# Thirteen query units ahead, halo keys later, spaced residual loads, and identity matmuls in TensorE's first waits

### Which function is being tuned?

```python
def layer(x):
    xn = layernorm(x)
    q, k, v = xn @ wq.T, xn @ wk.T, xn @ wv.T      # 16 query heads, 4 kv heads, 128 each
    mask = (kpos <= qpos) & ((kpos < 4) | (kpos >= qpos - 255))
    p = masked_softmax(q @ k.T / sqrt(128), mask)
    x = x + (p @ v).reshape(b, t, 2048) @ wo.T
    xf = layernorm(x)
    h = silu((xf @ gate_w.T) * gate_s) * ((xf @ up_w.T) * up_s)
    return x + (h @ down_w.T) * down_s
```

### What does the change do?

The halo keys of heads 0 and 1 are made one tile later; the keys of the other groups stay where they were. Thirteen query units instead of eight stand ahead of the attention, in banks 6 and 7 in turn, and the other 51 take steps 0 to 101 by halves; the first sink transpose, which writes bank 6, now also waits until unit 12 has been copied out. The four residual reads of the last quarter start one by one at later groups of the down product instead of together. TensorE gets 178 matmuls of the identity with itself (128 columns each) into bank 7, in five places before and between its first four transposes and before the first values; nobody reads their result.

```diff
--- before.py
+++ after.py
@@ -301,10 +301,12 @@
 
     def keys_at(i):
 
-        if i in (4, 5):
-            return ((0, i - 4),)
-        if i in (6, 7):
-            return ((1, i - 6),)
+        if i == 5:
+            return ((0, 0),)
+        if i == 6:
+            return ((0, 1), (1, 0))
+        if i == 7:
+            return ((1, 1),)
         if i in (8, 9):
             return ((0, i - 6), (1, i - 6))
         if 10 <= i < 18:
@@ -335,8 +337,10 @@
         kv, r = divmod(n, 16)
         return (4 * kv + r % 4, r // 4) if kv in (0, 3) else (4 * kv + r // 4, r % 4)
 
+    PRE = 13
+
     def q_bank(n):
-        return 6 + n % 2 if n < 8 else 7
+        return 6 + n % 2 if n < PRE else 7
 
     def wq_slot(head):
         return head if head < 4 else head % 2 if head < 12 else (0, 2, 3, 1)[head - 12]
@@ -351,25 +355,21 @@
 
     def q_at(n):
 
-        if n < 11:
-            return 8 + n, (0, 1)
-        if n < 101:
-            return 19 + (n - 11) // 2, ((n - 11) % 2,)
+        if n < 2 * (64 - PRE):
+            return PRE + n // 2, (n % 2,)
         return None
 
     def q_done(n):
 
-        if 1 <= n <= 11:
-            return 7 + n
-        if 13 <= n <= 101 and n % 2 == 1:
-            return 19 + (n - 13) // 2
+        if 2 <= n <= 2 * (64 - PRE) and n % 2 == 0:
+            return PRE + (n - 2) // 2
         return None
 
     def q_ready(eng, n):
-        if n < 8 and n % 2 == 0:
+        if n < PRE and n % 2 == 0:
             eng.wait_ge(v_q, n // 2 + 1)
         else:
-            eng.wait_ge(a_q, n // 2 + 1 if n < 8 else n - 3)
+            eng.wait_ge(a_q, n // 2 + 1 if n < PRE else PRE // 2 + n - PRE + 1)
 
     O_FIRST, O_IN = 103, 14
 
@@ -509,13 +509,23 @@
                               rhs=x[:, dc, :], start=(dc == 0), stop=(dc == DC - 1))
             k.then_inc(t_k, 1)
 
+        def keep_clock(times):
+            for _ in range(times):
+                pe.matmul(ph(7)[:, 0:128], lhsT=idh, rhs=idh, start=True, stop=True)
+
+        pe.wait_ge(m_idh, 16)
+        keep_clock(30)
         a_transposes(0)
+        keep_clock(45)
         a_transposes(1)
+        keep_clock(75)
         pe.wait_ge(m_wv[0], 16)
         for i in range(2):
             a_values(i, range(4))
         a_transposes(2)
+        keep_clock(20)
         a_transposes(3)
+        keep_clock(8)
         for i in range(2, 4):
             a_values(i, range(4))
         for part in range(1, 4):
@@ -537,7 +547,7 @@
             s = wq_slot(head)
             if half == 0:
                 pe.wait_ge(m_wq[s], 16 * wq_uses(head))
-                if n >= 8:
+                if n > PRE:
                     q_ready(pe, n - 1)
                 elif n >= 2:
                     q_ready(pe, n - 2)
@@ -603,6 +613,8 @@
         def sink_transpose(it):
 
             pe.wait_ge(v_sx, 2 * (it + 1))
+            if it == 0:
+                q_ready(pe, PRE - 1)
             if it >= 1:
                 pe.wait_ge(a_ao, it)
             pe.matmul(ph(6)[:, 0:128], lhsT=exs[it % 2].rearrange("p h s -> p (h s)"), rhs=idh,
@@ -625,7 +637,7 @@
             pe.matmul(ph(6), lhsT=vt[:, kv, qi + 2, :], rhs=ptb[it % 2][:, 2, :, :],
                       start=False, stop=True, skip_group_check=True).then_inc(t_pv, 1)
 
-        for n in range(8):
+        for n in range(PRE):
             q_half(n, 0)
             q_half(n, 1)
         for n in range(NSTEP):
@@ -925,7 +937,7 @@
         dve.wait_ge(m_gu, 32)
         dve.tensor_scalar_mul(us_sb, us_sb, HSCALE).then_inc(v_us, 1)
         dve.wait_ge(m_mask, 48)
-        for n in range(0, 8, 2):
+        for n in range(0, PRE, 2):
             q_evacuate(n)
         for n in range(NSTEP + 1):
             if o_done(n) is not None:
@@ -1282,7 +1294,7 @@
                 act.wait_ge(m_dsum[0], 32 * (D_ATT // 2))
             act.activation(xnt, x1t[x1_buf(t)], AF.Identity, bias=nb, scale=rs).then_inc(a_xn, 1)
 
-        for n in range(1, 8, 2):
+        for n in range(1, PRE, 2):
             q_evacuate(n)
             if n == 5:
                 sink_values()
@@ -1381,8 +1393,8 @@
                                       in_=dxt[hb, hf].rearrange("i p n -> p i n")).then_inc(m_xh, 16)
                 if G == 3:
 
-                    act.wait_ge(t_dg, 231 + 33)
                     for tp in range(4):
+                        act.wait_ge(t_dg, 231 + 44 + 4 * tp)
                         b = x1_buf(8 + tp)
                         act.wait_ge(m_spill[b], 16 * x1_uses(8 + tp))
                         act.dma_start(out=fin_x[tp], in_=dout[128 * (8 + tp):128 * (8 + tp) + 128, 1536:2048]
```

### Where does the old version spend its time?

The page is one execution under the profiler, slowest core; times in us unless marked ns, Lnnn a source line. Parts: engine busy times, 40 slices in busy tenths (PEclk is TensorE's granted clock), DMA queues, the critical chain, the costliest instruction groups (busy, mean ns, idle before and its releaser), DMA issues.

```text
span 2376.3 us, 36466 instructions; the slowest of 8 cores (2367.3 to 2376.3 us)
## 1 busy us (share of the span) xinstructions
PE 2338.7 (98%) x11846; PEld 1107.3 (47%) x11846; DVE 1279.2 (54%) x2466; ACT 782.7 (33%) x1639; POOL 190.1 (8%) x309
## 2 busy tenths in 40 slices
PE   5999999999999999999999999999999999999999
PEld 3544555555444444444444444444444444444444
DVE  5512677778335767676665521265656566561203
ACT  4533788888122332323233000013232333310000
POOL 1100000000000000000000011110000000000101
PEclk9999999999999999999999999999999999999999
DMA  9700565793665889988854579894444444446875
GB/s 223 187 23 14 110 134 128 149 193 108 198 209 169 181 168 183 183 177 171 178 113 89 160 187 233 220 164 84 85 86 88 88 89 89 89 133 169 199 217 143
DMA packets 162773, 345.08 MB, mean 145 GB/s; under 512 B 28952, under 2 KB 68888, under 8 KB 158496
## 3 DMA queue, kind: packets, MB, share of 16 engines
q0 software_dynamic: 45696, 154.42, 38.7%
q1 hardware_dynamic: 114208, 183.09, 24.7%
q10 hardware_dynamic: 2688, 5.24, 0.7%
HBM read 396.97 MB, written 78.12 MB: 200 GB/s over the span
## 4 chain that ended last, share of the span: by engine, by line
PE 94%; DMA 3%; DVE 1%; ACT 1%; issue 1%; SPq 0%; POOL 0%; DVEq 0%; ACTq 0%; POOLq 0%
PE pb L665 44%; PE pb L745 21%; PE pb L561 9%; PE pb L545 8%; PE pb L508 3%; PE pb L495 2%; PE pb L580 1%; PE pb L598 1%; DMA xb<-xo 1%; DMA dring<-dnsums 1%; PE pb L757 1%; DMA wkt_sb<-wkt 1%; PE pb L620 1%; PE pb L617 1%; PE pb L625 1%
## 5 line engine op out<-in xcount | busy, mean ns | idle before, releaser
L665 PE MATMUL pb<-xh,wraw 128*128 128x512 f16 x2816 | 636.7, 379 | 0.4 <-DVE xh L972 0.4
L665 PE MATMUL pb<-xh,wsum 128*128 128x512 f16 x2112 | 484.9, 379 | 0.0
L665 PEld LDWEIGHTS pb<-xh,wraw 128*128 128x128 f16 x2816 | 275.5, 98 | 332.6 <-issue 0.5
L665 PEld LDWEIGHTS pb<-xh,wsum 128*128 128x128 f16 x2112 | 206.7, 98 | 249.2
L745 PE MATMUL pb<-dring,h 128*128 128x512 f16 x1408 | 306.0, 379 | 0.3 <-DMA dring<-dnsums 0.3
L545 PE MATMUL pb<-xg,wqb 128*128 128x512 f16 x1024 | 237.6, 379 | 3.6 <-ACT qao L1232 3.4
L561 PE MATMUL pb<-wot,qao 128*128 128x512 f16 x1024 | 227.7, 380 | 1.2 <-ACT qao L1270 0.8
L745 PEld LDWEIGHTS pb<-dring,h 128*128 128x128 f16 x1408 | 137.7, 98 | 166.6 <-issue 0.7
L745 PE MATMUL pb<-dring,hs 128*128 128x512 f16 x968 | 210.8, 379 | 0.9 <-DMA dring<-dnsums 0.9
L1341 ACT COPY ev<-pb 128x512 f32<-128x512 f32 x88 | 51.7, 587 | 396.4 <-PE pb L665 383.9
L1003 DVE TENSOR_TENSOR ev<-ev,ev 128x512 f32<-128x512 f32 x88 | 60.9, 692 | 206.4 <-ACT ev L1355 206.4
(11 more groups left out here) (137 smaller groups left out, 2476.0 us busy)
## 6 DMA issues: line engine op xcount, KB each, us to landing
dring<-dnsums SPq DMA_DIRECT2D x297, 256.0 KB, 4.2
wraw<-gt POOLq DMA_DIRECT2D x44, 1024.0 KB, 8.8
wraw<-ut POOLq DMA_DIRECT2D x44, 1024.0 KB, 8.5
draw<-dnt POOLq DMA_DIRECT2D x44, 512.0 KB, 10.8
dnsums<-dsum SPq DMA_DIRECT2D x44, 512.0 KB, 9.3
dnsums<-draw SPq DMA_DIRECT2D x44, 384.0 KB, 7.9
xb<-xo SPq DMA_DIRECT2D x32, 512.0 KB, 9.9
x1t<-xo SPq DMA_DIRECT2D x16, 1024.0 KB, 6.7
```

The source lines that it names most:

```text
L665: i = pe.matmul(ph(bank), lhsT=w[:, c, :], rhs=x[:, :, c, :], start=(first and c == 0), stop=(c == 7), skip_group_check=True)
```

### How long did it take before?

| what | value |
|---|---|
| median time | 2377.38 us |
| the profiled execution's own time | 2377.87 us |
| its span on the slowest core, core 3 | 2376.3 us |
| spans of cores 0 to 3 | 2367.3, 2374.3, 2370.0, 2376.3 us |
| spans of cores 4 to 7 | 2374.9, 2368.7, 2374.7, 2369.0 us |
| TensorE matmuls busy, slowest core | 2338.7 us, 98% |
| VectorE, ScalarE, GpSimd busy | 1279.2, 782.7, 190.1 us |
| share of TensorE in the chain that ended last | 94% |

### What happened to the run time?

Run time went up by 1.6%.

The changed kernel took 2423.38 us, the median of four runs between 2396.32 and 2424.34, against 2377.89 us for the kernel before beside it. The ratio is 1.0162, with a 95% interval of 1.0102 to 1.0222: slower, where faster had been forecast, and outside the range given.

The account below looks back on a forecast made before the run. TensorE was taken to bound the kernel nearly everywhere. Savings of 4.3 + 3.2 + 0.6 = 8.1 us on core 3, about 3.5 on the fast cores, gave 2369.5 us, between 2366 and 2374.

Parts of the forecast that it names:

- second term: Query units of steps 0 to 10: halving them saves about eleven waits for the bank copy, 3.2 us on every core.
- The rival named: Attention steps 0 to 10: softmax chain no faster uncovered, five units paid twice, about 17 us, 2386 us; slower had chance 0.04.
- The halo keys: Before the query units, slowest core: key-weight wait and slow key matmuls go, 3.55 + 1.58 - 0.8 = 4.3 us.
- The identity matmuls: At the start: shorter first transposes and values, but the sixth tile's wait for VectorE swallows the gain: 0.
- The residual reads: Down product: at most the 1.2 us TensorE waits for the down weights, counted as 0.6 us.

### Why was the prediction wrong?

The forecast was 2369.5 us, faster by some 8 us; the changed kernel took 2423.38, against 2377.89 before. Of these 45.5 us about 20 were lost on every core and are explained; they alone put the time outside the range. The rest is the low clock of a pair of cores, which stays open.

- **The main cause, missed altogether: in which step a query unit begins.** The attention goes in steps that alternate: an odd step has the products with the values, an even one does not. A query unit may write its one bank only when ScalarE has copied the last one out. Before, eleven whole units filled steps 0 to 10 and each later one began in an odd step; with all 51 in halves from step 0 on, each begins in an even step. There only the scores and small transposes stand between the last unit and the next in the same bank, while ScalarE still has its exponentials and then the copy of 0.61 us before it; in an odd step the products with the values cover most of this. The step of the prediction that failed is its second term: it took the copy waits of the eleven whole units as saved (11 x 0.29 = 3.2 us) and held half units for free of waits. The wait went instead from 3.4 us in 16 waits to 22.8 us in 50, and every undisturbed core ended about 20 us later. Shifting the units by one step, with all else as changed, brought the wait to 2.1 us and the time on one chip from 2397.5 to 2399.6 us (without a pair) down to 2371.6 to 2376.6. Making the units of the kernel before begin in even steps, with nothing else, raised its waits from 3.4 to 20.8 us, its time by a ratio of 1.0102, and the end of the four cores that kept their clock from 2366 to 2379 us to 2390 to 2398.
- **The price of that term was misread too.** Of the 16 copy waits of the kernel before, eight stood at whole units, 1.8 us in all, and eight at units done in halves, 1.6 us. So to free every whole unit of its wait could not have given 3.2 us.
- **The rival named was the wrong one.** It was that the softmax chain of the first steps would lie bare once the whole units were halved, 17 us. The size was near by accident. With thirteen units ahead and the units in odd steps, the stretch from the first query unit to the first output product lasted 335.7 us on core 5, against 336.9 before; the chain was not the limit. These 1.2 us are also what the second term comes to in the right steps, and not 3.2: eight waits, 2.1 us, stay.
- **The halo keys were right in kind and a little large in size.** Said was that the wait of 3.55 us for the key weights and the slow keys behind it go, for 4.3 us net. The wait went, the keys took 1.95 us instead of 3.53, and core 3 reached its query units 3.7 us earlier (the other undisturbed cores 1.6 to 3.7). While the slow keys ran, from 53.8 to 57.4 us, TensorE's granted clock was 0.54; at the next such unit it was 1.00. One execution says little of the size: over all traces the latest undisturbed core began its query units at 177.5 to 179.0 us with the keys as before and at 174.1 to 175.7 us with the keys later, and the mean over cores fell by about 1.8 us. The wait stands on 19 of 24 cores in the three traces with the keys as before, and on none in the seven with the keys later. No run moved the keys alone.
- **The identity matmuls were right at 0.** On core 3 they shortened the early transposes from 1.86 to 1.05 us, but the sixth tile's transposes still waited for VectorE, at 46.26 us. Added to the kernel before by themselves, they gave a ratio of 0.9997 (0.9987 to 1.0007).
- **The residual reads.** 0.6 us was said, of the wait of 1.2 us for down weights on core 3. 0.9 us of it was still there after, and the stretch from the first feed-forward product to the end became 0.6 us shorter on core 3; on cores 0, 2 and 5 it stayed the same within 0.1 us. In another execution of the changed kernel the same wait on core 3 was 1.5 us, and in one of the kernel before, with the identity matmuls added, there was none, so 0.6 us is less than executions differ by. A gain is not shown, and no run undid this edit alone.
- **The pair of cores at a low clock was not foreseen and is not explained.** It lifted the median from about 2397 to 2423 us: in 4 of 8 executions of the changed kernel two neighbouring cores had a mean clock near 0.987. In the profiled one they stood at 0.81 from about 60 to 210 us, which cost core 7 some 26 us before its first query unit. It also came in 2 of 8 comparable executions without the identity matmuls, and in one of 38 of the kernel before, but in none of 22 with the units in odd steps. (In one further execution of that kind, while cores 4 to 7 had a clock of 0.88, all of cores 0 to 3 were at 0.987 and ended some 30 us later.) So it does not need the identity matmuls. Part of the difference is the chip: on one of them none of 39 executions had it, whatever the kernel. On the others it came in 6 of 12 executions with the changed kernel's units in even steps and in 1 of 35 of all other kernels. Why it is more frequent there is open: it begins long before the attention, where the kernels with even and with odd steps do the same, and no run told chance, the chip or the work of the neighbours apart. The Trainium skill, "TensorE: Matmul & The Clock Gate", section "Seeing it yourself", tells of a peak-current limiter that takes a whole die of four cores to 13/16 of the clock. The ratio fits the 0.81 measured; the extent does not, as cores 4 and 5 of the same die stayed at 1.00 under the same work, and there the measurement decides.

To price the waits by rows was right in method, though one row was misread. What failed was to take the short waits of the 45 units in halves (1.6 us in all) as given, without asking what covered the copy there. The rows on it were in the trace of before: the four products with the values between 351.73 and 352.60 us, and the copy's end at 352.73.

### What carries over to other kernels?

When work is moved along a software pipeline whose steps alternate, ask for each hand-over of a buffer which step it lands in and what covers it there; a shift by one step can cost more than the moved work could bring. Where a single bank is reused, put its next writer behind the longest other work of the step, or give it a second bank: the thirteen units ahead, with two banks in turn, had no wait at all. The Trainium skill, "Perfetto Trace Analysis", section "Matmuls", advises the same rotation of independent groups through banks, and here the trace agrees, with 0 waits against 50.

An engine's busy share of 98% before and after told nothing of a loss of 45 us; the idle column of one line told the part of it that every core had. And when the slowest of eight cores is the metric, read all eight before looking for one cause.

### What did the runs show of the hardware that was not expected?

- Two cores of a die can be granted a clock of 0.81 for some 150 us while the other two keep 1.00, and the execution is 26 us longer for it.
- The first 30 identity matmuls of core 3 took 3.36 us, 112 ns each, and the next 45 took 2.68 us, 60 ns each. Without them the first two groups of 16 transposes took 1.87 and 1.86 us, and with them both took 1.05. The same work costs nearly twice as much on a TensorE that has just begun or has hardly worked yet:

```profile
8.58 3.36 PE L514 MATMUL pb<-idh 128*128 128x128 f16 x30 [8.58 <-DMA idh<-ide]
12.38 1.05 PE L481 MATMUL pb<-idh,xnst 128*128 128x128 f16 x16 [0.45 <-DVE xnst L853]
13.27 2.68 PE L514 MATMUL pb<-idh 128*128 128x128 f16 x45
```

By the Trainium skill, "TensorE: Matmul & The Clock Gate", section "What's actually happening", the array starts at its lower clock of 1.2 GHz and activity brings it to 2.4. The durations here agree, while the granted clock in the trace reads 1.00 over both groups of identity matmuls, so this column does not show the level in the first microseconds. The shorter transposes gained nothing here, because the transposes of a later tile waited for VectorE.
